# A two-layer graph network on one core: the feed-forward's data flow, the first layer's value stores and the place of the weighted sum's loop changed together

## What was changed

**Values stage.** Keys and values get a DRAM tensor each. SP stores a pair's values right after the bias addition, in the slot in which it stored the keys of the pair before; `biased` waits for the values of the pair before alone, `divided` for its keys alone.

**Feed-forward.** Weights and the zero-fill are issued by SP in the route phase (the two biases of the second layer stay in the experts' phase, since their buffer is in use until then; the first layer's second bias becomes a 65th row of the second product). A row of `expert_in` gets a 257th column with the node's number (256 plus the node; plus 6400 more for the second choice, which DVE adds between the two halves of the scatters). In the experts' loop DVE takes that column out (a copy), puts a spare row's number where it is zero (a maximum), and POOL scatters the block straight to the nodes' own rows of `expert_out`. `merge_phase` then reads plain blocks of five tiles with SP, and the result goes out on ScalarE's queue.

**Weighted sum.** The wait in `weigh` is left out, the memset of `XN` is cut into 109, and the last two of ScalarE's three first copies into 16 each.

```diff
@@ values stage, SP
-                        sp.wait_ge(s_qk, done(n))
-                        sp.dma_start(flat(g.kv, n * (P * 2 * D) + D, [2 * D, P], [1, D]),
-                                     QKV[:, u, 2 * D:3 * D]).then_inc(s_kv[u], 16)
...
+                def values(i):
+                    for u in (0, 1):
+                        n = i * 2 + u
+                        sp.wait_ge(s_qkv, done(n))
+                        sp.dma_start(flat(g.kv[1], n * (P * D), [D, P], [1, D]),
+                                     QKV[:, u, 2 * D:3 * D]).then_inc(s_vo[u], 16)
...
+                            keys(i - 1)
+                        values(i)
+                        if not (first and p == 0):
+                            queries(i - 1)
@@ values stage, DVE: biased, divided
-                        dve.wait_ge(s_kv[u], landed(i - 1, 2))
+                        dve.wait_ge(s_vo[u], landed(i - 1))
...
-                        dve.wait_ge(s_kv[u], landed(i - 1, 2))
+                        dve.wait_ge(s_ko[u], landed(i - 1))
@@ route_phase, SP
+                expert_weights(sp, g, w, layer, cfg, fw)
+                sp.wait_ge(s_z, 1)
+                for k in range(0, cfg.steps, 4):
+                    m = min(4, cfg.steps - k)
+                    sp.dma_start(flat(g.xe, k * P * XE, [m * XE, P], [1, m * XE]), g.zeros[:, 0:m * XE]).then_inc(g.s_zero, 16)
@@ new
+def expert_weights(sp, g, w, layer, cfg, fw):
...
+    for c in (0, 1):
+        sp.dma_start(fw.W1[:, :, c, :], w1[:, c * P:(c + 1) * P, :].rearrange("e p h -> p e h")).then_inc(g.s_ffw, 16)
+    if not layer:
+        sp.dma_start(fw.B1[:, :], b1.rearrange("e h -> (e h)").partition_broadcast(P)).then_inc(g.s_ffw, 16)
+    for c in range(HC):
+        sp.dma_start(fw.W2[0:HR, c, :, :], w2[:, c * HR:(c + 1) * HR, :].rearrange("e p d -> p e d")).then_inc(g.s_ffw, 16)
...
@@ sort_phase, POOL and DVE
                 for j in range(J):
+                    if j % T == 0:
+                        pool.wait_ge(s_id, j // T + 1)
                     pool.indirect_dma_start(
...
-                        in_=cut(XROWS, (j % T) * RW, [1, D]), in_offset=None).then_inc(s_sc, 16)
+                        in_=cut(XROWS, (j % T) * RW, [1, XE]), in_offset=None).then_inc(s_sc, 16)
...
+                for k in range(1, TOP):
+                    dve.wait_ge(s_sc, 16 * k * T)
+                    number = cut(XROWS, D, [RW, T])
+                    dve.tensor_scalar(out=number, in0=number, scalar1=float(NP), scalar2=None, op0=ALU.add).then_inc(s_id, 1)
@@ experts_phase: ACT's store, POOL's scatter, DVE
-                        act.wait_ge(s_yo, done(k))
-                        act.dma_start(flat(g.ye, k * P * D, [D, P], [1, D]), YO[:, u, :]).then_inc(s_o[u], 16)
...
+                        pool.wait_ge(s_ix, done(k))
+                        pool.wait_ge(s_yo, done(k))
...
+                        pool.indirect_dma_start(
+                            out=flat(g.ye, 0, [D, ROWS], [1, D]),
+                            out_offset=bass.IndirectOffsetOnAxis(ap=IX[:, u:u + 1], axis=0),
+                            in_=YO[:, u, :], in_offset=None).then_inc(s_o[u], 16)
...
+                        dve.tensor_copy(cut(NO, k, [1, 1]), XI[:, u, D:XE]).then_inc(s_no, 1)
                         dve.tensor_copy(XT[:, u, :], px[:, u, 0:D]).then_inc(s_xt, 1)
...
+                        if again:
+                            dve.wait_ge(s_o[u], 16 * i)
+                        dve.wait_ge(s_no, done(k))
+                        dve.tensor_tensor(out=IX[:, u:u + 1], in0=cut(NO, k, [1, 1]), in1=TR[:, u:u + 1],
+                                          op=ALU.max).then_inc(s_ix, 1)
                         dve.wait_ge(s_y, done(k))
-                        dve.wait_ge(s_o[u], landed(i - 1))
@@ merge_phase
-                    pool.indirect_dma_start(
-                        out=Y[:, q % RING, :], out_offset=None, in_=flat(g.ye, 0, [D, cfg.steps * P], [1, D]),
-                        in_offset=bass.IndirectOffsetOnAxis(ap=g.rowi[:, j:j + 1], axis=0)).then_inc(s_g[q % RING], 16)
+                for m in range(GROUPS):
+                    if m >= 2:
+                        sp.wait_ge(s_add, (m - 1) * G * TOP)
+                    for k in range(TOP):
+                        sp.dma_start(Y[:, m % 2, k, :, :], flat(g.ye, (TRASH + k * NP + m * G * P) * D, [D, P], [P * D, G], [1, D])
+                                     ).then_inc(s_l[m % 2], 16)
@@ graph1_phase, DVE and ACT
-                dve.memset(cut(g.XN, 0, [1, T * AW]), 0.0).then_inc(s_z, 1)
+                for a in range(0, T * AW, 122):
+                    last = dve.memset(cut(g.XN, a, [1, min(122, T * AW - a)]), 0.0)
+                last.then_inc(s_z, 1)
...
                 def weigh(i, b, j):
                     k = i * U + j
-                    dve.wait_ge(s_pa, fin(k - 4))
...
-                for b in range(RINGS):
-                    act.activation(IX[:, b, :], cut(g.srci, b * U, [1, U]), ACT.Copy).then_inc(s_ix, 1)
+                act.activation(IX[:, 0, :], cut(g.srci, 0, [1, U]), ACT.Copy).then_inc(s_ix, 1)
+                for b in range(1, RINGS):
+                    for j in range(U):
+                        last = act.activation(IX[:, b, j:j + 1], cut(g.srci, b * U + j, [1, 1]), ACT.Copy)
+                    last.then_inc(s_ix, 1)
```

More of the change, by code:

```diff
@@ L488, in _ @@
             def _(sp):
-                for s in (*s_kv, *s_qo):
+                for s in (*s_ko, *s_vo):
+                    sp.sem_inc(s, 16)
+                for s in s_qo:
                     sp.sem_inc(s, 32)
@@ L496, in _, with keys @@
                 sp.dma_start(C[:, 0:H], w.L0_mix_temperature.partition_broadcast(P)).then_inc(s_w, 16)
-                def stores(i):
+                def keys(i):
                     for u in (0, 1):
@@ L515, in pairs @@
                         sync_pair(graph, sp, a * 2, p, last)
+                        i = a * FIVE + p
                         if not (first and p == 0):
-                            stores(a * FIVE + p - 1)
+                            keys(i - 1)
+                        values(i)
+                        if not (first and p == 0):
+                            queries(i - 1)
                 graph.sync_half(sp, 0, 0)
                 rounds(sp, pairs)
-                stores(PAIRS0 - 1)
-                for s in (*s_kv, *s_qo):
+                keys(PAIRS0 - 1)
+                queries(PAIRS0 - 1)
+                for s in (*s_ko, *s_vo):
+                    sp.wait_ge(s, landed(PAIRS0 - 1))
+                for s in s_qo:
                     sp.wait_ge(s, landed(PAIRS0 - 1, 2))
@@ L1485, in _ @@
                     dve.sem_inc(s, 2)
+                dve.memset(g.zeros[:, :], 0.0).then_inc(s_z, 1)
                 dve.wait_ge(s_w, 32)
@@ L1674, in _ @@
                 dve.wait_ge(s_cn, 2)
-                dve.tensor_tensor_scan(out=INC[:, :], data0=CN[:, :], data1=zero[:, :], initial=0.0, op0=ALU.add,
+                dve.tensor_tensor_scan(out=INC[:, :], data0=CN[:, :], data1=A[:, :], initial=0.0, op0=ALU.add,
                                        op1=ALU.add).then_inc(s_inc, 1)
@@ L1805, in _ @@
                     hidden(i)
-                    store(i - 1)
-                store(TURNS - 1)
+            @block.gpsimd
+            def _(pool):
+                with pool.Fori(0, TURNS) as i:
+                    for u in (0, 1):
+                        k = i * 2 + u
+                        pool.wait_ge(s_ix, done(k))
+                        pool.wait_ge(s_yo, done(k))
+                        pool.sem_inc(s_gp, 1)
+                        pool.indirect_dma_start(
+                            out=flat(g.ye, 0, [D, ROWS], [1, D]),
+                            out_offset=bass.IndirectOffsetOnAxis(ap=IX[:, u:u + 1], axis=0),
+                            in_=YO[:, u, :], in_offset=None).then_inc(s_o[u], 16)
                 for s in s_o:
-                    act.wait_ge(s, landed(TURNS - 1))
+                    pool.wait_ge(s, 16 * TURNS)
             @block.vector
             def _(dve):
-                for s in (s_xt, s_hb, s_ht, s_yo):
+                for s in (s_xt, s_hb, s_ht, s_yo, s_no, s_ix):
                     dve.sem_inc(s, 2)
+                if HK > HR:
+                    dve.memset(HT[HR:HK, :, :], 1.0).then_inc(s_one, 1)
+                else:
+                    dve.sem_inc(s_one, 1)
+                for u in (0, 1):
+                    dve.tensor_scalar(out=TR[:, u:u + 1], in0=g.pcol[:, :], scalar1=float(u * P), scalar2=None,
+                                      op0=ALU.add).then_inc(s_tr, 1)
+                dve.wait_ge(s_tr, 2)
                 def of_steps(k, count):
@@ L1860, in _ @@
                 turned(0)
-                with dve.Fori(1, TURNS - 1) as i:
+                ex = of_steps(0, 4)
+                hidden(1, ex[2:4])
+                inputs(2)
+                outputs(0, ex[0:2], False)
+                turned(1)
```

(34 more changed lines are left out.)

220 lines of the change are left out of this document (109 added, 111 removed).

## What the kernel has to compute

```python
xn = layernorm(x)
x = x + L0_gnn(xn) + L0_mix(xn)     # mean over neighbours; normalised q, k with a polynomial kernel
x = x + L0_ffn(layernorm(x))        # 32 experts, the best one for each node
xn = layernorm(x)
x = x + L1_gnn(xn) + L1_mix(xn)     # attention over neighbours, 8 heads; squared linear attention
x = x + L1_ffn(layernorm(x))        # 8 experts, the best two, weighted by the softmax

def L0_ffn(x):                      # hidden size 64
    e = argmax(x @ router_w.T + router_b)
    h = relu(x @ W1[e] + b1[e])
    return relu(h @ W2[e] + b2[e])

def L1_ffn(x):                      # hidden size 512
    p = softmax(x @ gate_w + gate_b)
    return sum(p[e] * (gelu(x @ W1[e] + b1[e]) @ W2[e] + b2[e]) for e in top2(p))

def L1_gnn(x, src, dst):            # out[d] = sum over edges s->d of softmax_d(a_src[s] + a_dst[d]) * (x @ W)[s]
    ...
```

## The kernel as it stood

| what | us |
|---|---|
| runs: median (lowest to highest) | 5437.14 (5421.52 to 5447.06) |
| profiled execution, its own time | 5432.89 |
| its span | 5431.1 |
| values stage | 142 to 690 |
| keys, queries, mean | 690 to 2327 |
| first feed-forward: norms and route, sort, experts, merge | 2327, 2430, 2533, 2818 to 2893 |
| second layer's projections and mix | 2893 to 3250 |
| weighted sum | 3250 to 4452 |
| second feed-forward: norms and route, sort, experts, merge | 4505, 4612, 4784, 5288 to 5431 |

### One profiled run, no edit

How to read it: one execution, slowest core, us unless ns; L and a number is a source line. 1 busy time by engine, 2 the same in 40 slices (tenths; PEclk the granted TensorE clock), 3 DMA queues, 4 the chain that set the end, 5 groups by cost and what they waited for, 6 DMA issues and landing times. The chain is left out here.

```text
span 5431.1 us, 86827 instructions
## 1 busy us (share of the span) xinstructions
PE 3664.3 (67%) x14954; PEld 2292.5 (42%) x14955; DVE 3365.2 (62%) x8775; ACT 1713.2 (32%) x5347; POOL 2865.8 (53%) x2394
## 2 busy tenths in 40 slices
PE   0677667677899999550865995666766764049990
PEld 0333322222677777440643563333433434026660
DVE  4555567676999999651445556777777776024443
ACT  1233344343233223110002434555555551001110
POOL 1655488688788888113013326777777731510006
PEclk9888788788999999855558996777677775579995
DMA  8465577677677677705223104444444420431114
GB/s 281 90 109 103 103 120 118 97 117 99 107 107 104 102 102 99 212 30 173 89 86 129 41 18 111 118 120 117 115 115 116 116 61 2 178 134 63 62 57 143
DMA packets 425013, 578.86 MB, mean 107 GB/s; under 512 B 65828, under 2 KB 361083, under 8 KB 422260
## 3 DMA queue, kind: packets, MB, share of 16 engines
q0 software_dynamic: 184000, 280.60, 30.2%
q1 hardware_dynamic: 211176, 245.10, 14.9%
q10 hardware_dynamic: 29664, 51.54, 2.5%
HBM read 321.80 MB, written 256.05 MB: 106 GB/s over the span
## 5 line engine op out<-in xcount | busy, mean ns | idle before, releaser
L355 POOL DMA_INDIRECT agg<-rows,idx x880 | 1524.2, 1732 | 494.9 <-ACT rows L333 266.7
L2625 POOL DMA_INDIRECT ring<-projected,ix x880 | 866.0, 984 | 349.1 <-issue 235.6
L2910 PE MATMUL pa<-weighted,one_hot 128*128 128x264 f32 x1760 | 755.3, 556 | 337.7 <-DVE weighted L2751 326.4
L368 PE MATMUL pr<-XN,mt 128*128 x1760 | 670.1, 470 | 21.2 <-ACT rows L333 0.4
L2910 PEld LDWEIGHTS pa<-weighted,one_hot 128*128 128x128 f32 x1760 | 389.1, 256 | 603.6 <-issue 319.2
L1964 POOL DMA_INDIRECT y_in<-expert_out,expert_row x150 | 143.7, 958 | 857.6 <-PEq L1957 809.1
L339 ACT ACTIVATE mt<-pm 128x128 f32<-128x128 f32 x880 | 242.0, 275 | 754.6 <-PE pm L377 743.3
L2751 DVE TENSOR_TENSOR weighted<-ring,step_weight 128x264 f32<-128x264 f32 x880 | 365.5, 420 | 134.4 <-issue 126.2
L333 ACT ACTIVATE rows<-pr 128x260 f32<-128x260 f32 x880 | 341.0, 387 | 306.4 <-PE pr L368 280.2
L2840 ACT ACTIVATE one_hot<-distance,ones 128x128 f32<-128x128 f32 x880 | 353.4, 402 | 249.2 <-PE pa L2910 228.8
L2760 DVE TENSOR_TENSOR XN<-pa,XN 128x264 f32 x880 | 376.5, 428 | 83.1 <-PE pa L2910 58.0
(11 more groups left out here) (379 smaller groups left out, 6249.2 us busy)
## 6 DMA issues: line engine op xcount, KB each, us to landing
src_rows<-srows SPq DMA_DIRECT2D x110, 512.0 KB
agg<-WS ACTq DMA_DIRECT2D x16, 1625.0 KB, 27.3
agg_in<-agg SPq DMA_DIRECT2D x40, 650.0 KB, 7.1
xi<-expert_in SPq DMA_DIRECT2D x190, 128.0 KB, 2.1
expert_out<-yo ACTq DMA_DIRECT2D x190, 128.0 KB, 1.7
expert_in<-zeros SPq DMA_DIRECT2D x47, 512.0 KB, 5.2
agg<-rows,idx POOLq DMA_INDIRECT x880
ring<-projected,ix POOLq DMA_INDIRECT x880
```

Source lines behind the costliest of these rows:

```text
L355: pool.indirect_dma_start(out=self.g.agg[a][:, :], out_offset=bass.IndirectOffsetOnAxis(ap=self.IDX[:, h, j:j + 1], axis=0), in_=self.R[:, ...
L368: pe.matmul(self.pr[:, j % 2, 0:GW], self.MT[:, j % 4, :], cut(self.g.XN, at * GW, [1, GW]), start=True, stop=True).then_inc(self.s_r, 1)
L2625: pool.indirect_dma_start(out=RG[:, b, j, :], out_offset=None, in_=flat(g.xp, 0, [XW, NP], [1, XW]), in_offset=bass.IndirectOffsetOnAxis(a ...
L2910: pe.matmul(pa[:, j % 4, 0:AW], OH[:, j % 4, :], PR[:, j % 4, :], start=True, stop=True).then_inc(s_pa, 1)
```

## Measured

The edit saved 4.8% of the run time.

Four runs of the changed kernel have a median of 5177.0 us (5169.1 to 5179.6), four of the kernel before beside them 5436.0 (5421.5 to 5447.1): a ratio of 0.952, with a 95% interval of 0.950 to 0.954. The profiled execution has a span of 5177.8 us against 5431.1. The forecast was 5170.

The account below looks back on a forecast made before the run. The limit was taken to change by stage: waits between engines, DVE and POOL, TensorE, POOL's gathers. Terms -70 - 29 - 56 + 0 - 70 - 42 = -267 took 5432.9 us to 5166, about 5170; range 5090 to 5270.

Parts of the forecast that it names:

- Values stage: First layer's values stage: storing values right after the bias addition removes DVE's 83.7 us store wait; -70 us.
- Rival 2: Values stage: the store wait only gives way to the wait for TensorE's products; term -15, total 5225, chance 0.11.
- Sort: Both layers' sorts: with the zero-fill moved into the route phase, POOL's scatters start sooner; -8 and -21 us, sum -29.
- Start of the experts: Both layers' experts: weights loaded earlier let the first transpose start sooner; -34 and -22 us, sum -56.
- Experts' loops: Both layers' experts: added DVE operations and POOL's scatters stay beside TensorE; 0 us.
- rivals 3 and 4: First-layer experts' clock rises, 5130, chance 0.06; second-layer experts' clock falls to the lower level, 5600, chance 0.04.
- First merge: First layer's merge: plain loads replace POOL's gathers; -12, less 5 to 7 for the first group, taken as -5 us.
- about 1.0 us a tile with semaphores: First layer's merge: DVE's pace for its three operations a tile, against POOL's 1.25 us; worth -12 us.
- the late first group: First layer's merge: a first load of 640 instead of 128 KB costs 5 to 7 us.
- Last merge: Second layer's merge: plain loads replace 150 gathers, ten groups of 6.3 us; -65 us.
- Weighted sum: Second layer's weighted sum: DVE's code-fetch stalls at 17 branches, 54 us, end; POOL's pace lets -42 us through.
- signs by which the prediction was to be known as wrong: Instruction packets stay, experts' loops change length or clock, or a merge group's loads land later than 8 us.

Follow-up runs that it names:

- d_drain: The changed kernel with a drain of POOL's queue at the head of every turn of the experts' loops: 5169.9 us, ratio 0.951.
- c_shift: The kernel before with only the memset ahead of the weighted sum cut into 21 pieces, no wait removed: 5419.8 us, ratio 0.996.
- c_nosplit: The changed kernel with the memset ahead of the weighted sum in one piece again, the wait still removed: 5210.4 us, ratio 0.958.
- c_graph: The kernel before with the weighted sum's edits alone (wait removed, memset and ScalarE's copies in pieces): 5445.0 us, ratio 1.001.
- q_weigh: The changed kernel with DVE's product in the weighted sum cut to four of eight heads, POOL's gathers untouched: 5159.0 us in a single run.
- b_ffn: The kernel before with the feed-forward's edits alone: 5271.5 us, ratio 0.970.

## Looking back

### Why the prediction came out right, and where its steps missed

The sum was -267 and the spans differ by 253. Step by step:

- **Values stage: right.** The wait for the store went, 83.7 us, and the stage gave 64 of them. Rival 2, the products' wait taking its place, got 21 us of it, not 55. The stage itself came to 457 us, not near 480, since the prediction counted 37 us of the keys stage with it; the term doesn't hang on that.
- **Sort: right.** -5.9 and -23.6 for -8 and -21. The stop between the two halves of the scatters is 2.5 us in after's timeline, not 5.
- **Start of the experts: right at the start, wrong at the end.** The first transpose comes 2.0 us after SP's first issue in the first layer (36.9 before) and 10.45 in the second (11.3 was implied); that is -34.4 and -23.1 for -34 and -22. But the terms left out that the store's move to POOL changes who ends the phase: from the last result (`yo`) to the stage's end it took 2.2 and 3.7 us before and takes 10.4 and 12.5 now, +8.2 and +8.8. `d_drain` gets 5.3 and 8.3 of them back. The trace of before had the sign: 11.9 us between the second sort's last scatter and the next phase's first weights.
- **Experts' loops: 0 was mis-sized in the first layer.** No clock changed, 0.50 and 1.00 before and after, and no scatter came late (rivals 3 and 4 didn't occur; both take idle time or holes to move the clock, which no run shows); the turn lost 0.31 us, 10 us over the loop, most of it from the 65th row, for which the prediction has no term. With the 8.2 us of POOL's end the two errors there nearly cancel.
- **First merge: -5 was mis-sized; it measured -23.7.** The steps that failed are "about 1.0 us a tile with semaphores" and the late first group. DVE goes through its 50 tiles from 4.5 to 41.9 us of the stage, 0.75 us a tile (1.24 before, at POOL's pace), and its first addition comes 1.0 us later than before, not 5 to 7. POOL's end of block had no part in it: in both kernels the stage ends 0.5 us after DVE's last operation.
- **Last merge: right**, -66.0 for -65. The 6.3 us a group, taken between DVE's pace and a single load's landing, came out at 6.4, through the loads: with two buffers the queue ran empty (DMA share 0.82, and 0.95 with four).
- **Weighted sum: right mechanism, -42 for -30.8, and luck in the place.** The stalls did end: the product's idle time with nothing waited for fell from 126.2 to 76.0 us, near the 54 that were worked out, and POOL was the ceiling as argued. The step that let 42 of the 54 through was mis-sized: of the 42.1 us in which POOL waits for DVE, 100 times 0.30 are only the distance between any two gathers, so some 12 us were real, and by the same count 2 us of the `issue` row. On POOL's list the stage's 31 us are these 14 us of waits, 8 us of shorter gathers (984 and 976 ns on the mean) and 10 us at the end, where the stage now ends 37.3 us after the last gather instead of 47.7; 1 us was lost at the start. A round took 63.58 us before on the mean of 16, and takes 61.45, where POOL's own pace is 61.5. No row of before shows that the place of a loop decides, and that this one would come to lie well was not worked out at all; the runs show 90 packets going to 7 by 20 instructions ahead of the loop (`c_shift`), and 6 to 90 by 108 fewer (`c_nosplit`). The argument given for it, three operations fewer in each turn, falls by `c_graph`, which has them gone and keeps its 90 packets.

So the total came out within 0.2% by luck in part, as misses of both signs cancelled: 19 us too little at the first merge and 10 in the first loop; 11 too much at the weighted sum, 6 at the values, 17 at the experts' ends, and some 13 in stages that the change doesn't touch. Two of the signs by which the prediction was to be known as wrong did show: the first layer's loop has another length, and some loads of the last merge landed 8.1 to 9.1 us after their issue, past the 8 that it names. Neither moved the total far.

### What to carry to other kernels

Where the waits of a stage are in a ring of engines, find the one whose idle intervals are all equal to its fixed distance (here POOL, 0.3 us at most in after): it sets the pace, and its count times its period is what the round keeps when another engine is made lighter (60.7 of 61.5 us in `q_weigh`). When a store or load changes engines, ask which engine then ends the block and what it must still finish (here POOL, with a DRAIN of 8.9 us). A loop that stalls at its branch with nothing to wait for may cost or gain time by instructions ahead of it that have no other use (here 28 to 37 us of a stage of some 1200), so compare edits to such a loop only with its place held fixed: `c_graph` would have been read as "the edits bring nothing".

### What the hardware showed that was not expected

- The phases behind POOL's scatters begin late in after, and later the more scatters there were: from the last scatter's end to SP's next load it is 9.1 us after 50 of them (first sort), 10.2 after 82 (first experts), 11.9 after 100 (second sort) and 12.6 after 108 (second experts), but 3.9 where POOL had emptied its queue in every turn. POOL's DRAIN instruction at the end of the block is 4.1, 6.7, 8.2 and 8.9 us of these, and 0.2 us of the last.
- The weighted sum was 18 us shorter in `b_ffn`, where none of its code changed, DVE's stalls of up to 5.1 us stayed and the instruction packets rose from 90 to 171. No run here explains it.
- A product over 65 rows was shorter than over 64, 635 against 672 ns by the trace, whose ends of products are modelled, at the same granted clock of 0.50; the turn of the loop, 5.67 against 5.86 us, bears it out.
